# A transformer layer with routed experts: spare blocks behind experts with one block, and all gate and up weights cast ahead

**Profiler page.** The page is one execution under the profiler, slowest core; times in us unless marked ns, Lnnn a source line. Parts: engine busy times, 40 slices in busy tenths (PEclk is TensorE's granted clock), DMA queues, the critical chain, the costliest instruction groups (busy, mean ns, idle before and its releaser), DMA issues.

```text
span 3530.9 us, 38480 instructions; the slowest of 8 cores (3448.4 to 3530.9 us)
## 1 busy us (share of the span) xinstructions
PE 2939.2 (83%) x13830; PEld 1306.9 (37%) x14086; DVE 1113.2 (32%) x1669; ACT 695.2 (20%) x882; POOL 853.0 (24%) x891
## 2 busy tenths in 40 slices
PE   6999878899998978998887556866879988789985
PEld 3444333343444433443333222422334433343332
DVE  6444455664455300211111000101111111113665
ACT  4212356674334100000000000000000000001111
POOL 0000100000000030002444222523445544451222
PEclk9999999999999989999999687978889999999997
DMA  8487799997557639778679998499652167526885
GB/s 241 67 114 111 125 124 110 112 110 116 163 173 202 126 74 140 103 126 224 193 211 242 236 238 191 138 222 244 171 117 66 54 176 166 106 37 226 288 283 210
DMA packets 140455, 562.57 MB, mean 159 GB/s; under 512 B 68572, under 2 KB 77020, under 8 KB 92224
## 3 DMA queue, kind: packets, MB, share of 16 engines
q0 software_dynamic: 110048, 400.67, 59.0%
q1 hardware_dynamic: 30224, 159.42, 12.9%
HBM read 1316.49 MB, written 208.71 MB: 432 GB/s over the span
## 4 chain that ended last, share of the span: by engine, by line
PE 57%; DMA 23%; DVE 8%; issue 5%; another core or an unknown queue 3%; ACT 2%; POOL 1%; SPq 0%; DVEq 0%; POOLq 0%; ACTq 0%
DMA w<-rw,widx 15%; PE f_ps L1228 13%; PE f_ps L1059 11%; PE qkv_ps L459 8%; PE f_ps L1243 7%; PE av_ps L580 3%; PE l_ps L578 3%; PE s_ps L566 3%; DMA x_scratch<-ao 3%; DMA yg<-y_scratch 2%; PE f_ps L642 2%; DVE rl L600 2%; PE d_ps L1414 2%; DMA w<-rwb_scratch,widx 1%
## 5 line engine op out<-in xcount | busy, mean ns | idle before, releaser
L1228 PE MATMUL f_ps<-w,xT 128*128 128x512 bf16 x2960 | 705.3, 391 | 101.2 <-DMA w<-rw,widx 56.9
L1243 PE MATMUL f_ps<-w,hbT 128*128 128x512 bf16 x1457 | 416.4, 447 | 218.9 <-DMA w<-rw,widx 157.1
L1059 PE MATMUL f_ps<-qT,ring 128*128 128x512 bf16 x2005 | 454.3, 386 | 47.4 <-DVE hst L1094 23.7
L1228 PEld LDWEIGHTS f_ps<-w,xT 128*128 128x128 bf16 x3008 | 296.1, 100 | 491.9 <-issue 165.8
L1148 POOL DMA_INDIRECT w<-rw,widx x282 | 279.4, 991 | 569.8 <-PE f_ps L1243 360.0
L1148 POOL DMA_INDIRECT w<-rwb_scratch,widx x282 | 281.2, 997 | 314.8 <-PE f_ps L1228 209.5
L1243 PEld LDWEIGHTS f_ps<-w,hbT 128*128 128x128 bf16 x1504 | 156.5, 109 | 459.3 <-issue 347.2
L1276 DVE TENSOR_TENSOR hb<-f_ps,gt 128x512 bf16<-128x512 f32 x94 | 65.0, 692 | 787.2 <-PE f_ps L1228 408.5
L1059 PEld LDWEIGHTS f_ps<-qT,ring 128*128 128x128 bf16 x2048 | 202.0, 99 | 297.8 <-issue 65.5
L591 ACT ACTIVATE PT<-s_ps 128x1024 bf16<-128x1024 f32 x272 | 278.6, 1025 | 159.4 <-PE s_ps L566 159.4
L459 PE MATMUL qkv_ps<-ln1T,wslot 128*128 128x512 bf16 x1255 | 275.1, 379 | 2.3 <-ACT vsb L384 0.9
(11 more groups left out here) (171 smaller groups left out, 2241.0 us busy)
## 6 DMA issues: line engine op xcount, KB each, us to landing
rwb_scratch<-rwa POOLq DMA_DIRECT2D x96, 1024.0 KB, 18.3
x_t<-x SPq DMA_DIRECT2D x32, 1024.0 KB, 9.3
yg<-y_scratch SPq DMA_DIRECT2D x16, 2048.0 KB, 14.7
ring<-sw POOLq DMA_DIRECT2D x32, 512.0 KB, 14.4
x_scratch<-ao SPq DMA_DIRECT2D x16, 1024.0 KB, 10.6
xe<-x_scratch SPq DMA_DIRECT2D x16, 1024.0 KB, 9.9
out<-o SPq DMA_DIRECT2D x16, 1024.0 KB, 4.4
wslot<-wq POOLq DMA_DIRECT2D x16, 512.0 KB, 7.6
```

The costliest lines, as they stand in the source:

```text
L1059: m = e.matmul(self.fps[2 + G % 4], w[:, i * 128:(i + 1) * 128], self.ln2T[:, i * T + tc * 512:i * T + (tc + 1) * 512], start=(i == 0), st ...
L1228: m = e.matmul(self.fps[q], self.xT[:, x0 + i * BLK:x0 + (i + 1) * BLK], self.w[:, q * 8192 + i * 512:q * 8192 + (i + 1) * 512], start=Fal ...
L1243: m = e.matmul(self.fps[4 + dc % 2], self.hbT[:, fg * 128:(fg + 1) * 128], self.w[:, (8 + dc) * 4096 + fg * 512: (8 + dc) * 4096 + (fg + 1 ...
```

**Starting point.**

| what | before |
|---|---|
| time, median of 3 | 3515.98 us |
| the profiled execution: its time, span of its slowest core (core 0) | 3532.46 us, 3530.9 us |
| spans of the eight cores | 3448.4 to 3530.9 us |
| TensorE busy over the span | 2939.2 us (83%) |
| attention and before | 0 to about 830 us |
| output projection, from about 830 to 1140 us | DMA share 0.60 to 0.74 |
| shared experts, gate and up, 1140 to 1640 us | DMA share 0.71 |
| routed stage, 1640 to 3215 us (1575 us) | TensorE busy 1215.2 us, DMA share 0.67 |
| chain of waits: DMA w<-rw, DMA x_scratch<-ao | 15%, 3% of the span |
| DMA, 1800 to 1850 us | share 1.02, 278 GB/s |
| DMA, 2550 to 2600 us | share 0.98, 192 GB/s |
| DMA, 3050 to 3100, 3100 to 3150, 3150 to 3200 us | 58, 42, 13 GB/s |

**Task.**

```python
x = x + layernorm(attention(layernorm(x), Wq, bq, Wk, bk, Wv, bv, Wo, bo))    # causal, 16 q heads, 4 kv heads, rotary
x = x + layernorm(ffn(layernorm(x), ...))

def ffn(x, wa, rg, rgb, rw1, rb1, rw2, rb2, sg, sgb, sw1, sb1, sw2, sb2):     # 16 routed experts, 2 shared, F = 1024
    aff = sigmoid(x @ wa)
    topk_p, topk_i = top_k(aff, 2); topk_p /= sum(topk_p)
    expert = lambda x, g, gb, w1, b1, w2, b2: (gelu(x @ g + gb) * (x @ w1 + b1)) @ w2 + b2
    return x + sum(expert(x, shared)) + sum(topk_p * expert(x, routed))
```

**Modification.** Two things. The placing of rows (`vector_place`) counts the blocks of each expert (`nb`) and the blocks left of 47 (`spare`); experts with exactly one block get a second, empty one, in order, as long as spares last. The fourth quarter of the gate and up weights (chunks 6 and 7) moves to the array that is cast ahead: 128 casts in place of 96, the 32 added ones put as 6 into the projection to q and k, 14 into the output projection and 12 into the shared experts. The indices of the chunks, six per block before, become twelve.

```diff
-ROWS_A = NE * 6 * 128
-ROWS_B = NE * 6 * 128
+ROWS_A = NE * 8 * 128
+ROWS_B = NE * 4 * 128
...
-    s["rwa"] = np.concatenate([g[:, 0], u[:, 0], g[:, 1]], axis=1).reshape(ROWS_A, 4096)
+    s["rwa"] = np.concatenate([g[:, 0], u[:, 0], g[:, 1], u[:, 1]], axis=1).reshape(ROWS_A, 4096)
...
             if oc >= 2:
                 self.gpsimd_cast(e, oc - 2)
+            if oc >= 2 and oc % 3 == 1:
+                self.gpsimd_cast(e, 96 + oc // 3 - 1)
...
-        for k in range(8):
-            e.wait_ge(s.p_wo, 8 * k + 1)
-            self.gpsimd_cast(e, 58 + k)
+        for k in range(22):
+            e.wait_ge(s.p_wo, 3 * k - 2 if k else 1)
+            self.gpsimd_cast(e, 58 + k if k < 8 else 94 + k)
...
+        one, rank, spare = P(2, 0, 16), P(2, 16, 32), P(2, 240, 241)
+        e.tensor_scalar(one, nb, 1.0, None, ALU.is_equal)
+        e.reduce_sum(spare, nb, AXX).then_inc(s.v_sp, 1)
+        e.wait_ge(s.v_sp, 1)
+        e.tensor_tensor(self.by_tile(P(10)), self.by_tile(P(11)), self.over_tiles(one), ALU.mult)
+        e.tensor_scalar(spare, spare, -1.0, float(NB), ALU.mult, ALU.add).then_inc(s.v_sp, 1)
+        e.wait_ge(s.v_sp, 2)
+        e.reduce_sum(rank, self.by_tile(P(10)), AXX).then_inc(s.v_sp, 1)
+        e.wait_ge(s.v_sp, 3)
+        e.tensor_tensor(rank, rank, spare.broadcast_to([128, 16]), ALU.is_le).then_inc(s.v_sp, 1)
+        e.wait_ge(s.v_sp, 4)
+        e.tensor_tensor(one, one, rank, ALU.mult).then_inc(s.v_sp, 1)
+        e.wait_ge(s.v_sp, 5)
+        e.tensor_tensor(nb, nb, one, ALU.add).then_inc(s.v_sp, 1)
+        e.wait_ge(s.v_sp, 6)
...
                 self.gpsimd_cast(e, 64 + 2 * ft)
                 self.gpsimd_cast(e, 65 + 2 * ft)
+            if 2 <= ft < 14:
+                self.gpsimd_cast(e, 114 + ft)
...
-        e.wait_ge(s.cv_out, 16 * 96)
+        e.wait_ge(s.cv_out, 16 * 128)
...
-                    in_=self.rwb if c < 6 else io["rw"],
+                    in_=self.rwb if c < 8 else io["rw"],
                     in_offset=bass.IndirectOffsetOnAxis(
-                        ap=self.widx[:, b * 6 + c % 6:b * 6 + c % 6 + 1], axis=0),
-                    bounds_check=last_a, oob_is_err=False
+                        ap=self.widx[:, b * 12 + c:b * 12 + c + 1], axis=0),
+                    bounds_check=last_a if c < 8 else last_d, oob_is_err=False
```

More of the change, by code:

```diff
@@ L73, in prep_shared @@
     g, u = half(ins["L0_ffn_rg"]), half(ins["L0_ffn_rw1"])
-    s["rwa"] = np.concatenate([g[:, 0], u[:, 0], g[:, 1]], axis=1).reshape(ROWS_A, 4096)
[L75 to L78, removed]
+    s["rwa"] = np.concatenate([g[:, 0], u[:, 0], g[:, 1], u[:, 1]], axis=1).reshape(ROWS_A, 4096)
+    s["rw"] = ins["L0_ffn_rw2"].reshape(NE, 8, 128, 4, 512).transpose(0, 3, 2, 1, 4
+                                                                      ).reshape(ROWS_B, 4096)
     s["sw"] = chunks(ins["L0_ffn_sg"], ins["L0_ffn_sw1"], ins["L0_ffn_sw2"], NSH)
@@ L96, in prep_shared @@
     s["bval"] = (wide * np.arange(NB)).astype(np.float32)
-    s["ccol"] = (np.arange(6)[None, :] * 128 + pcol).astype(np.float32)
+    s["ccol"] = (np.arange(8)[None, :] * 128 + pcol).astype(np.float32)
     s["tid"] = (np.arange(2 * TTN)[None, :] * 128 + pcol).astype(np.int32)
@@ L140 @@
     ("bval", [128, NB], F32),
-    ("ccol", [128, 6], F32),
+    ("ccol", [128, 8], F32),
     ("tid", [128, 2 * TTN], I32),
@@ L158 @@
     "b2_in", "p_t4", "v_t4", "p_af", "a_af",
-    "v_dp", "v_ms", "p_rk", "v_cb", "p_ct", "v_ct", "v_ad", "v_wi", "v_gx",
+    "v_dp", "v_sp", "v_ms", "p_rk", "v_cb", "p_ct", "v_ct", "v_ad", "v_wi", "v_gx",
     "tz_out", "tk_out", "tk_in", "fin_in",
@@ L229, in place @@
         self.bval = small("bval", 384, NB, F32)
-        self.ccol = small("ccol", 640, 6, F32)
+        self.ccol = small("ccol", 640, 8, F32)
         self.tid = small("tid", 2688, 2 * TTN, I32)
@@ L250, in place @@
         self.gt = at("gt", Z + 12 * K, 2 * 512, BF16)
-        self.widx = at("widx", Z + 14 * K, NB * 6, U32)
+        self.widx = at("widx", Z + 14 * K, NB * 12, U32)
         E = Z + 17 * K
@@ L934, in vector_place @@
         e.wait_ge(s.v_dp, 28)
-        same, row = a[:, 64:64 + NB], a[:, 128:128 + NB]
+        same, row, rowd = a[:, 64:64 + NB], a[:, 128:128 + NB], a[:, 192:192 + NB]
         e.wait_ge(s.x1_out0, 128)
         e.wait_ge(s.x1_out1, 128)
-        e.tensor_tensor(same[:, 1:NB], eb[:, 1:NB], eb[:, 0:NB - 1], ALU.is_equal
-                        ).then_inc(s.v_dp, 1)
-        e.tensor_scalar(row, eb, 768.0, None, ALU.mult).then_inc(s.v_dp, 1)
+        e.tensor_tensor(same[:, 1:NB], eb[:, 1:NB], eb[:, 0:NB - 1], ALU.is_equal)
+        e.tensor_scalar(rowd, eb, 512.0, None, ALU.mult).then_inc(s.v_dp, 1)
+        e.tensor_scalar(row, eb, 1024.0, None, ALU.mult).then_inc(s.v_dp, 1)
         e.wait_ge(s.v_dp, 30)
+        e.scalar_tensor_tensor(rowd[:, 1:NB], same[:, 1:NB], SKIP, rowd[:, 1:NB],
+                               ALU.mult, ALU.add)
         e.scalar_tensor_tensor(row[:, 1:NB], same[:, 1:NB], SKIP, row[:, 1:NB],
@@ L944, in vector_place @@
         e.wait_ge(s.v_dp, 31)
-        e.tensor_tensor(self.widx.rearrange("p (j c) -> p j c", c=6),
-                        row.unsqueeze(2).broadcast_to([128, NB, 6]),
-                        self.ccol.unsqueeze(1).broadcast_to([128, NB, 6]), ALU.add
+        w3 = self.widx.rearrange("p (j c) -> p j c", c=12)
+        e.tensor_tensor(w3[:, :, 8:12], rowd.unsqueeze(2).broadcast_to([128, NB, 4]),
+                        self.ccol[:, 0:4].unsqueeze(1).broadcast_to([128, NB, 4]), ALU.add)
+        e.tensor_tensor(w3[:, :, 0:8], row.unsqueeze(2).broadcast_to([128, NB, 8]),
+                        self.ccol.unsqueeze(1).broadcast_to([128, NB, 8]), ALU.add
                         ).then_inc(s.v_wi, 1)
@@ L1131, in gpsimd_routed @@
         last_a = e.to_reg(ROWS_A - 1)
+        last_d = e.to_reg(ROWS_B - 1)
         last_t = e.to_reg(T - 1)
```

**Predicted.** The routed stage, where the change acts first, was taken as bound by weight loads. Moved spares -54, bf16 reads -50 and added casts +50 gave about -55 us: 3460 us, range 3390 to 3530.

**Effect.** New time over old: 1.0094, so slower.

The change makes the kernel slower: 1.0094 times the time before, 95% interval 1.0074 to 1.0114. In three runs it took 3543.1, 3546.68 and 3550.19 us, against 3510.03 to 3517.2 us for four runs before; repeated in a later set, beside its own runs of the kernel before, it gave 1.0089 (1.0044 to 1.0134). Some executions of either kernel run slower at a lower clock on a die; they are left out of every time here, and as the first profile after was one of them, the rows after are those of the repeated run, whose slowest core (core 4) spans 3546.6 us.

A forecast was written before the change was run, and what follows sets the result against it.

The forecast's parts named there:

- The routed stage is bound by weight loads.: Routed stage: 1575 us against 47 x 25.7 = 1208 us, so some 365 us are waits for weights.
- Each spare block moved behind an expert with one block saves 10.8 us, 54 us in sum.: Routed stage: a pair costs 68.1 us in place of 53.2, sparing 25.7 at the end; about five, 54 us less.
- price for a pair of blocks with one expert: Routed stage: 25.7 us without a load plus 42.4 us where a lone new expert arrives, 68.1 us.
- Reading two more of an expert's twelve chunks as bf16 saves 50 us.: Routed stage: 3.8 against 5.5 us per MB written gives 3.4 us per expert, some 50 us over 15 changes.
- The early stages have slack for most of the added casts: Losses: 25 us in the output projection, 15 in the shared experts, 5 in q and k, 5 for sw2 casts.
- The two terms on the side of the gain: Routed stage: moved spare blocks save 54 us and bf16 reads of two more chunks some 50 us.
- The strongest way to the other side: Both earlier stages DMA-held: projection grows 70 us, shared weights' ring starves 80 us, 3560 us; slower by over 0.2% 0.13.
- One more price: Casts of the shared down weights (sw2) now meet real loads: another 5 us lost.

**Why the prediction was wrong.**

The forecast was 3460 us, faster, in a range that ended at 3530; the kernel came to about 3547 us, slower by 0.9%. The main cause of the outcome is the 32 added casts from f32 to bf16 in DRAM: with them left out and all else as in the changed kernel, the time is 3349 us, 0.9536 times that of before. So they cost about 198 us, more than the 165 us that the rest of the change gains. Point by point:

- *The routed stage is bound by weight loads.* Right. Its length fell from 1534.8 to 1350.2 us while the number of its matmuls stayed the same.
- *Each spare block moved behind an expert with one block saves 10.8 us, 54 us in sum.* Right in kind, too small. With the moved blocks alone the routed stage fell by 100 us in the median, and by 13.4 and 21.5 us for each moved block on two cores with six. The forecast's price for a pair of blocks with one expert, 68.1 us, was about right: the pairs of core 0 took 63 to 68 us, those of core 7 stepped through 37 + 30 us. What was too low is the price of the single block that the pair replaces. The forecast took 53.2 us for it, the shortest of four steps in one run of such experts; the others were 58.2, 59.0 and 59.6 us. It also took five spare blocks on the slowest core; there were six.
- *Reading two more of an expert's twelve chunks as bf16 saves 50 us.* Too small as well: from the run with moved blocks alone to the one with bf16 reads and no added casts, the routed stage fell from 1434.9 to 1343.5 us, 91 us, or 6.1 us for each of 15 changes of expert where the forecast had 3.4 us.
- *The early stages have slack for most of the added casts; they lose 50 us in all, with the casts of the shared down weights.* This step failed. They lost 31 + 62 + 104 = 196 us, of which 33 us are the same matmuls at a lower granted clock (0.97, 0.88 and 0.90 in place of 1.00, 0.96 and 0.97) and the rest is idle time of TensorE. The prediction took one cast for 9.4 us, read a DMA share of 0.71 over 500 us as 145 us of free time, and let 113 us of casts nearly vanish in it, for a loss of 15 us. With 0, 6 and 12 casts added, the shared experts' stage took 493.2, 544.2 and 591.9 us, 8.2 us for each cast, close to its full price. In the output projection, where the share was 0.60 to 0.74, the reading half held: 7 casts cost nothing, the other 7 cost 56 us, against the 25 us forecast for all. The projection to q and k took 6 casts for 5 us in the forecast and for 31 us on the chip; its weights, loaded behind the casts in the same queue, landed after 16.1 us in place of 7.6.

The two terms on the side of the gain were too small by about 81 us together, and yet the loss outgrew them.

Why the idle share of the shared stage was no room can be read in the trace only in part. A piece of it lies in a stretch in which GpSimd issues 32 small scatters for the routing table, 0.96 us each and 39 us together. The casts are issued by the same engine in order, so no new one can start in that gap. Two windows of core 7 before the change, about those scatters (busy us of PE, PEld, DVE, ACT, POOL; clock, DMA share, GB/s):

```profile
1260.00:1290.00 30.00, 30.00 (x141) 13.58 (x140) 3.75 (x5) 2.75 (x4) 13.32 (x15) 1.00 0.31 66
1290.00:1320.00 30.00, 30.00 (x141) 13.61 (x140) 3.00 (x4) 2.95 (x5) 21.78 (x26) 1.00 0.28 56
```

The DMA share is 0.31 and 0.28 there; over the scatters alone it is 0.12 to 0.19 on the eight cores. That makes some 33 us of idle DMA time, an estimate from these shares, out of the 490 x (1 - 0.74) = 127 us of the whole stage on this core, so it is about a quarter of it. The DMA row of core 3, forty equal slices of its shared stage in tenths, shows the same hole before the change and after it:

```profile
DMA  9829377392944005689998989868696979577999
```

```profile
DMA  2359998993984049998999999989899998989792
```

Behind the hole, the row before is mostly at 6 to 9; after, it is mostly at 8 and 9. The share is no plain measure of work, though: the first three slices after, at 2 to 5, moved 101 to 120 GB/s, as much as many full ones. What stayed the same is the rate: in the medians of the eight cores the stage moved 134.5, 133.5 and 134 GB/s with 0, 6 and 12 casts added, so every added byte made it longer.

What TensorE met first was a store. On core 3 the store of the tile `hst`, which VectorE fills and which has two buffers, landed in 21.2 us with no added cast, in 29.3 us with half of them and in 45.4 us with all, though it is issued from another engine. TensorE's wait for VectorE's free buffer was 22.4, 56.5 and 76.2 us there, and 21, 55 and 78 us in the medians of the eight cores, so the first six casts cost about 33 of their 51 us in this way. A third buffer for that tile, tried with all the casts, won back only 22 of the stage's 99 us that the casts had cost, moved a part of the wait to the weights of the shared experts, and left the DMA share at 0.99. With all the casts, then, the store was the wait in sight, and what stood behind it, by the share of 0.99 and the unchanged rate, was the time that all the transfers together need. Whether with half of them the store's landing time alone was the cause, no run shows.

The Trainium skill, on the page DMA: Bandwidth & Descriptors, section Issuing engines are not separate DMA queues, says that transfers of all issuing engines end up on the same 16 DMA engines and interleave. By that rule a store from SyncE would be slowed by GpSimd's casts, and the landing times of the store agree.

The strongest way to the other side that the forecast named, both stages held by DMA, 70 us in the output projection and 80 us in the shared one, is in kind what happened (62 and 104 us); slower was given a chance of 0.13. That its time, 3560 us, lies close to the measured one is partly luck: both the losses and the gains were larger than it took.

One more price was named, 5 us for the casts of the shared down weights, which fall among real loads once the spare blocks are moved. No run takes these casts out, so it stays open. The final stage as a whole hardly changed: counted from the last routed matmul to its own last one it took 275.8 us before and 277.8 us after in the eight cores' medians. Counted from the last gate and up matmul it seems to grow on cores 4 and 5, from 284.8 to 320.6 us on core 4. These cores have a single block for the last expert, and it comes after the spare blocks have been used up on earlier ones, so its weights arrive in the very last block, and the waits of that block's down matmuls are then counted in. Core 4 after, the timeline of TensorE at the end of the routed stage:

```profile
3196.18 3.19 PE L1266 MATMUL f_ps<-w,hbT 128*128 128x512 bf16 x7 [6.40 <-DMA w<-rw,widx]
3205.01 3.57 PE L1266 MATMUL f_ps<-w,hbT 128*128 128x512 bf16 x8 [5.64 <-DMA w<-rw,widx]
3216.84 3.57 PE L1266 MATMUL f_ps<-w,hbT 128*128 128x512 bf16 x8 [8.26 <-DMA w<-rw,widx]
3229.47 3.34 PE L1266 MATMUL f_ps<-w,hbT 128*128 128x512 bf16 x8 [9.06 <-DMA w<-rw,widx]
```

Four waits of 5.6 to 9.1 us stand in one block. From its last routed matmul on, core 4 took 275.9 us against 275.0 before.

What stays open: whether the DMA engines of each core or the DRAM that all cores share sets the rate of some 134 GB/s in the shared stage; no run here used fewer cores or moved the casts' bytes in another way. Why the idle share of that stage outside the scatters took in none of the first six casts isn't shown either. And where in the stages before the 32 casts would cost least wasn't tried.

**What to carry to other kernels.**

Work moved "ahead" into other stages has to be priced in those stages, one at a time: measure with none, half and all of it, since one stage here took seven casts for nothing and another charged in full from the first six. A mean DMA share under 1 isn't free time by itself: look at the share in slices, at who issues, and at the transfers that TensorE stands close behind, since these land later with every transfer that is added. When a wait on a store appears, give it a buffer more and see whether the wait goes or only moves: that helps to tell a latency from an exhausted resource.

**What the runs showed that was not expected.**

- An empty block put between two weight loads costs little: before the change single blocks in such a run on core 0 took 53.2 to 59.6 us and an empty one at the end about 25 us; with the moved blocks alone a pair of blocks with one expert took 63 to 68 us there, and with both parts of the change 58.0 us.
- The gains add: 100 us from the moved blocks and 91 us from bf16 reads against 185 us for both in the routed stage.
- In the shared stage the eight cores' medians of GB/s stayed at 134.5, 133.5 and 134 with 0, 6 and 12 added casts, while the DMA share rose from 0.77 to 0.85 and 0.89, and with the third buffer it was 0.99 at 131 GB/s: the share rose and the bytes per microsecond didn't.
- With the casts alone, without the moved blocks, the kernel took 3599 to 3618 us, against 3547 us with both parts and 3514 us before: the part of the change that pays (3433 to 3453 us by itself) hid more than half of the loss of the other.
- The clock moved with the idle time: in the routed stage, at 0.94 in place of 0.90, the same matmuls took 66 us less, a third of what that stage gained.
